# One more chunk pair of the first feed-forward layer by seven block products, with the low parts before it on VectorE

**Profile.** One profiled execution on the slowest core, in us unless ns is written; L12 is line 12 of the kernel. 1 busy time (PEld: TensorE's weight loads), 2 busy tenths in 40 slices (PEclk: granted clock), 3 DMA queues, 4 the chain that ended last, 5 costly groups with the idle time before them and its releaser, 6 DMA issues.

```text
span 292.7 us, 4528 instructions; the slowest of 8 cores (292.1 to 292.7 us)
## 1 busy us (share of the span) xinstructions
PE 288.2 (98%) x1686; PEld 253.5 (87%) x1686; DVE 188.0 (64%) x345; ACT 180.0 (62%) x355; POOL 151.5 (52%) x83
## 2 busy tenths in 40 slices
PE   8999999999999999999999999999999999999996
PEld 8998888998989898878988898888989898878785
DVE  3888994789595637854565756367646448366763
ACT  2466337565655656264877768667776768685841
POOL 3637436733414123433669495937956474479400
PEclk9999999999999999999999999999999999999999
DMA  6975502534322237204174657474757456248911
GB/s 149 316 236 161 180 11 92 154 115 135 118 87 86 92 123 218 71 0 144 54 200 119 203 158 240 133 198 128 226 149 197 160 157 205 72 153 257 255 54 36
DMA packets 12405, 42.75 MB, mean 146 GB/s; under 512 B 1376, under 2 KB 1632, under 8 KB 12384
## 3 DMA queue, kind: packets, MB, share of 16 engines
q1 hardware_dynamic: 12384, 42.47, 48.3%
HBM read 42.21 MB, written 0.26 MB: 145 GB/s over the span
## 4 chain that ended last, share of the span: by engine, by line
PE 91%; ACT 3%; DMA 2%; DVE 1%; POOL 1%; issue 1%; ACTq 0%
PE bank L1164 17%; PE bank L1166 17%; PE bank L1165 17%; PE bank L1268 5%; PE bank L1267 5%; PE bank L1266 5%; PE bank L1389 3%; PE bank L1424 3%; PE bank L1429 2%; PE bank L1425 2%; DMA raw<-w_gu_dram 2%; PE bank L1436 2%; PE bank L1221 2%; PE bank L1404 1%; PE bank L1412 1%; PE bank L1348 1%
## 5 line engine op out<-in xcount | busy, mean ns | idle before, releaser
L471 POOL TENSOR_TENSOR wq_lo<-raw,wq_hi 128x1024 fp32r<-128x1024 f32 x15 | 36.0, 2421 | 34.9 <-ACT wq_hi L566 28.2
L471 POOL TENSOR_TENSOR gu_lo<-raw,gu_hi 128x1024 fp32r<-128x1024 f32 x10 | 27.6, 2773 | 21.9 <-ACT gu_hi L566 21.8
L1164 PE MATMUL bank<-d_hi,h_hi 128*128 128x512 f32 (+1 forms) x72 | 28.4, 394 | 0.0
L1165 PE MATMUL bank<-d_lo,h_hi 128*128 128x512 f32 (+1 forms) x72 | 27.7, 385 | 0.0
L1166 PE MATMUL bank<-d_hi,h_lo 128*128 128x512 f32 (+1 forms) x72 | 27.7, 384 | 0.0
L676 ACT ACTIVATE scores<-scores,neg_max 128x512 f32<-128x512 f32 (+3 forms) x32 | 17.7, 557 | 6.3 <-DVE neg_max L983 6.2
L1000 DVE TENSOR_TENSOR pt_lo<-bank,pt_hi 128x512 fp32r<-128x512 f32 (+2 forms) x24 | 13.2, 554 | 12.5 <-ACT pt_hi L685 12.3
L983 DVE CUSTOM_DVE_ANT_0 scores<-bank,dist 128x512 f32<-128x512 f32 (+3 forms) x32 | 14.3, 485 | 9.7 <-PE bank L1166 9.7
L471 POOL TENSOR_TENSOR c_lo<-raw,c_hi 128x1024 fp32r<-128x1024 f32 x4 | 10.0, 2502 | 17.1 <-ACT c_hi L566 17.1
L1164 PE MATMUL bank<-wv_hi,n_hi 128*128 128x256 f32 x64 | 18.1, 284 | 0.0
L1165 PE MATMUL bank<-wv_lo,n_hi 128*128 128x256 f32 x64 | 18.1, 283 | 0.0
(11 more groups left out here) (242 smaller groups left out, 988.0 us busy)
## 6 DMA issues: line engine op xcount, KB each, us to landing
raw<-w_gu_dram SPq DMA_DIRECT2D x23, 512.0 KB, 4.8
raw<-w_q_dram SPq DMA_DIRECT2D x16, 512.0 KB, 4.5
raw<-w_o_dram SPq DMA_DIRECT2D x16, 512.0 KB, 5.3
raw<-w_d_dram SPq DMA_DIRECT2D x14, 512.0 KB, 5.0
raw<-w_v_dram SPq DMA_DIRECT2D x4, 512.0 KB, 3.9
raw<-w_k_dram SPq DMA_DIRECT2D x4, 512.0 KB, 4.3
x_others<-x_dram SPq DMA_DIRECT2D x3, 256.0 KB, 6.6
raw<-w_gu_dram SPq DMA_DIRECT2D x2, 256.0 KB, 4.7
```

What stands on the lines that cost most here:

```text
L471: pool.tensor_tensor(lo, raw[w % RING][:, :], f(hi), ALU.subtract).then_inc(low_pool_done, 1)
L1164: pe.matmul(dst, w_hi, m_hi, start=first, stop=False)
L1165: pe.matmul(dst, w_hi, m_lo, start=False, stop=False)
```

**Starting point.**

| what | value |
|---|---|
| median of 3 runs | 295.15 us |
| the profiled execution, its own time | 294.68 us |
| its span in the trace (slowest core) | 292.7 us |
| spans of the 8 cores | 292.1 to 292.7 us |
| granted TensorE clock, every core | 1.000 |
| TensorE (PE) busy | 288.2 us (98%) |
| VectorE (DVE) busy | 188.0 us (64%) |
| ScalarE (ACT) busy | 180.0 us (62%) |
| GpSimd (POOL) busy | 151.5 us (52%) |
| chain that ended last, TensorE's share | 91% |
| TensorE's waits between 10 and 160 us | one, of 0.4 us |

**Reference program.**

```python
x = x + 0.5 * ffn(layernorm(x))              # x: 2 x 512 x 512, f32
x = x + attention(layernorm(x), w_qkv, w_o)  # 32 query heads, 8 KV heads, head size 128, causal, distance bias
x = x + 0.5 * ffn(layernorm(x))
# ffn: nx = x * rsqrt(mean(x*x) + 1e-5) * ln_w
#      (silu(nx @ gate.T) * (nx @ up.T)) @ down.T      gate, up: 1792 x 512, down: 512 x 1792
```

**Patch.** Chunk pair 2 (chunks 4 and 5) joins the pairs made by seven products. In the order of a pair's products, number 2 of gate and up moves from fifth place to second, ahead of the down products; pair 2's other products run without down products at their end. VectorE takes over the low parts of gate/up panels 2 to 4, of every down panel and of pair 2's first mixed weights. On VectorE, gating a chunk and making its low part become separate calls with other work between them, and on ScalarE likewise silu and high part. The two output-projection panels of head group 0 are loaded two rounds earlier, with their low parts on GpSimd. The second layer takes its pairs in order 0, 1, 2. Left out below: four index renames in waits of `high` (WINO[3] to WINO[-1], WINO[2] to WINO[-2]).

```diff
@@ -43,15 +43,15 @@
 WARM_KEEP = 6
 
 
-WINO = [3, 4, 5, 6]
+WINO = [2, 3, 4, 5, 6]
 WINO_CHUNKS = [2 * p + e for p in WINO for e in range(2)]
 PLAIN = [c for c in range(NC) if c not in WINO_CHUNKS]
-MIX = [("g", 1), ("u", 1), ("g", 6), ("u", 6), ("g", 7), ("u", 7), ("g", 5), ("u", 5), ("g", 2), ("u", 2),
+MIX = [("g", 1), ("u", 1), ("g", 2), ("u", 2), ("g", 6), ("u", 6), ("g", 7), ("u", 7), ("g", 5), ("u", 5),
        ("g", 4), ("u", 4), ("g", 3), ("u", 3)]
 
 
 FFN1_START = [("gu", 0), ("gu", 1), ("gu", 2), ("d", 0)]
-FFN1_STEP = {0: [("gu", 3)], 1: [("gu", 4), ("d", 1)], 2: [("gu", 5)], 3: [("gu", 6), ("d", 2)], 4: [("gu", 7)],
+FFN1_STEP = {0: [("gu", 3)], 1: [("gu", 4)], 2: [("d", 1)], 3: [("gu", 5)], 4: [("gu", 6), ("gu", 7), ("d", 2)],
              6: [("gu", 8), ("gu", 9), ("d", 3)], 8: [("gu", 10), ("gu", 11), ("d", 4)],
              10: [("gu", 12), ("gu", 13), ("d", 5)],
              12: [("q", 0, 0), ("d", 6), ("q", 0, 1), ("v", 0), ("k", 0)]}
@@ -82,8 +82,8 @@
     queries = [("q", g, 0), ("q", g, 1)] if g < NG else [("o", NG - 1, 0), ("o", NG - 1, 1)] if g == NG else []
     if i == NG - 2:
         queries = [("o", i, 1)]
-    outs = [("o", i, 0), ("o", i, 1)] if 0 <= i < NG - 2 else []
-    keys = [("k", g // 2)] if g % 2 == 0 and g < NG else []
+    outs = [("o", i, 0), ("o", i, 1)] if 0 < i < NG - 2 else []
+    keys = [("k", g // 2)] if g % 2 == 0 and g < NG else [("o", 0, 0), ("o", 0, 1)] if i == -2 else []
     values = [("v", g // 2)] if g % 2 == 0 and g < NG else []
     if i == NG - 1:
         values = [("gu2", 2, 0), ("gu2", 2, 1), ("d2", 2)]
@@ -93,7 +93,7 @@
 
 
 
-PAIRS2 = [2, 1, 0] + list(range(3, NPAIR))
+PAIRS2 = list(range(NPAIR))
 HELD2 = [0, 1]
 BUFFER2 = [(HELD2 + [2, 3])[s % 4] for s in range(NPAIR)]
 FFN2_FIRST = [("gu2", 3, 0), ("gu2", 3, 1)]
@@ -116,7 +116,8 @@
 NUMBER = {panel: w for w, panel in enumerate(STREAM)}
 
 
-LOW_ON_DVE = ({("gu", 1), ("d", 0)} | {("gu", 2 * p + 1) for p in WINO} | {("d", 3), ("d", 4), ("d", 5), ("d", 6), ("q", 0, 1), ("k", 0)} | {("o", g, 1) for g in range(NG - 2)} |
+LOW_ON_DVE = ({("gu", c) for c in range(1, 5)} | {("gu", 2 * p + 1) for p in WINO} | {("d", n) for n in range(NPAIR)} |
+              {("q", 0, 1), ("k", 0)} | {("o", g, 1) for g in range(1, NG - 2)} |
               {("gu2", s, 1) for s in range(3, NPAIR)} | {("d2", s) for s in range(2, NPAIR)})
 
 
@@ -261,14 +262,14 @@
         x_others = place("x_others", [P, QT - 1, D], F32, o_at)
 
         mix_bytes = 7 * pair_bytes // 2
-        mix_at = [wq_at, wq_at + mix_bytes]
+        mix_at = [wq_at + mix_bytes, wq_at]
         c_hi = [place(f"c_hi{n}", [P, 2, 2, KT, P], F32R, mix_at[n]) for n in range(2)]
         c_lo = [place(f"c_lo{n}", [P, 2, 2, KT, P], F32R, mix_at[n] + pair_bytes) for n in range(2)]
         s12_hi = [place(f"s12_hi{n}", [P, 2, 2, 2, P], F32R, mix_at[n] + 2 * pair_bytes) for n in range(2)]
         s12_lo = [place(f"s12_lo{n}", [P, 2, 2, 2, P], F32R, mix_at[n] + 5 * pair_bytes // 2) for n in range(2)]
         s4_hi = [place(f"s4_hi{n}", [P, 2, 2, P], F32R, mix_at[n] + 3 * pair_bytes) for n in range(2)]
         s4_lo = [place(f"s4_lo{n}", [P, 2, 2, P], F32R, mix_at[n] + 13 * pair_bytes // 4) for n in range(2)]
-        t_at = mix_at[1] + mix_bytes
+        t_at = mix_at[0] + mix_bytes
         t_hi = place("t_hi", [P, 4, 2, 2 * P], F32R, t_at)
         t_lo = place("t_lo", [P, 4, 2, 2 * P], F32R, t_at + pair_bytes)
         assert t_at + 2 * pair_bytes <= work_at
@@ -494,16 +495,13 @@
                 pool.tensor_tensor(s12_lo[b][:, :, :, :, :], s12[:, :, :, :, :], f(s12_hi[b][:, :, :, :, :]),
                                    ALU.subtract).then_inc(s12_low_done, 1)
 
-            low(("gu", 2))
-            for c in range(NC):
-                for panel in FFN1_STEP.get(c, []):
-                    if panel == ("gu", 2 * WINO[1]):
-                        pool.wait_ge(t_low_done, 2)
+            for pair in WINO:
+                if pair == WINO[0]:
+                    pool.wait_ge(t_low_done, 2)
+                for panel in FFN1_STEP[2 * pair]:
                     low(panel)
-                if c == 3:
-                    s12_low(WINO[0])
-                elif c // 2 + 1 in WINO[1:] and c % 2 == 0:
-                    s12_low(c // 2 + 1)
+                if pair != WINO[-1]:
+                    s12_low(pair + 1)
             rstd_of(QT, 1)
             rstd_of(QT + 1, 1)
 
...
@@ -580,10 +578,11 @@
                         src = psum[:, :].rearrange("p (k t r) -> p k t r", k=KT, t=QT)[:, ks, :, :]
                         act.copy(by_block(n_hi)[:, ks, :, a, :], src).then_inc(n_hi_done, 1)
 
-            def ffn_step(c):
-
+            def ffn_silu(c):
                 act.wait_ge(gu_done, plain_count(c))
                 act.activation(silu[c % 2][:, :], ffn_g[c % 2][:, :], ACT.Silu).then_inc(silu_done, 1)
+
+            def ffn_high(c):
                 act.wait_ge(h_done, c + 1)
                 act.copy(h_hi[c % HELD][:, :], hf[c % 2][:, :]).then_inc(h_hi_done, 1)
 
@@ -610,6 +609,8 @@
                 act.wait_ge(mixed_done, mixed(pair, "u", 1))
                 act.wait_ge(h_done, 2 * pair)
                 act.copy(mix_y("u"), mix_x("u")).then_inc(mix_copied, 1)
+                act.wait_ge(mixed_done, mixed(pair, "g", 2))
+                act.activation(silu_pair[:, 0, EARLY], mix_x("g"), ACT.Silu).then_inc(mix_silu_done, 1)
                 high(panels[0])
                 act.wait_ge(mixed_done, mixed(pair, "g", 6))
                 act.copy(silu_pair[:, 1, EARLY], mix_y("g")).then_inc(mix_copied, 1)
@@ -628,8 +629,6 @@
                 else:
                     high(panels[2])
                     high(panels[3])
-                act.wait_ge(mixed_done, mixed(pair, "g", 4))
-                act.activation(silu_pair[:, 0, EARLY], mix_x("g"), ACT.Silu).then_inc(mix_silu_done, 1)
                 act.wait_ge(mixed_done, mixed(pair, "g", 3))
                 act.activation(silu_pair[:, 0, LATE], mix_y("g"), ACT.Silu).then_inc(mix_silu_done, 1)
                 act.wait_ge(mix_added, made_before(pair, 4) + 3)
@@ -712,14 +711,21 @@
                 if c in WINO_CHUNKS[0::2]:
                     mix_unit(c // 2, FFN1_STEP[c])
                 elif c in PLAIN:
-                    ffn_step(c)
-                    for panel in FFN1_STEP.get(c, []):
-                        high(panel)
+                    ffn_silu(c)
                     if c == 1:
+                        high(("gu", 4))
+                    elif c == 2:
+                        high(("d", 1))
+                    elif c == 3:
+                        high(("gu", 5))
+                    ffn_high(c)
+                    if c == 0:
+                        high(("gu", 3))
+                    elif c == 1:
                         tokens_high()
-                    elif c == 3:
+                    elif c == 2:
                         sums_high(WINO[0], 0)
-                    elif c == 4:
+                    else:
                         sums_high(WINO[0], 1)
             act.activation(table_warm[:, 1:2], half_power[:, 0:1], ACT.Exp).then_inc(table_loaded, 1)
 
@@ -844,12 +850,14 @@
                 dve.wait_ge(high_done, w)
                 dve.tensor_tensor(lo, raw[w % RING][:, :], f(hi), ALU.subtract).then_inc(low_dve_done, 1)
 
-            def ffn_step(c):
+            def ffn_gate(c):
                 dve.wait_ge(silu_done, plain_count(c))
                 if c >= 2:
 
                     dve.wait_ge(h_lo_done, c - 1)
                 dve.tensor_tensor(hf[c % 2][:, :], ffn_u[c % 2][:, :], silu[c % 2][:, :], ALU.mult).then_inc(h_done, 1)
+
+            def ffn_low(c):
                 dve.wait_ge(h_hi_done, c + 1)
                 dve.tensor_tensor(h_lo[c % HELD][:, :], hf[c % 2][:, :], f(h_hi[c % HELD][:, :]),
                                   ALU.subtract).then_inc(h_lo_done, 1)
@@ -873,6 +881,11 @@
                 dve.tensor_tensor(s4[:, :, :, :], first[:, :, 2:, :], s12[:, 1, :, :, :],
                                   ALU.subtract).then_inc(sums_done, 1)
 
+            def first_s12_low():
+                dve.wait_ge(sums_high_done, 1)
+                dve.tensor_tensor(s12_lo[0][:, :, :, :, :], s12[:, :, :, :, :], f(s12_hi[0][:, :, :, :, :]),
+                                  ALU.subtract).then_inc(s12_low_done, 1)
+
             def s4_low(pair):
                 b = WINO.index(pair) % 2
                 dve.wait_ge(sums_high_done, made_before(pair, 2) + 2)
@@ -885,17 +898,19 @@
                 dve.wait_ge(n_lo_done, rows_to(2 * n + 1))
                 dve.tensor_tensor(out[:, :, :], f(n_hi[:, :, tokens]), f(n_lo[:, :, tokens]), ALU.add).then_inc(n_full, 1)
 
-            def mix_tokens():
+            def mix_tokens(part):
                 b11, b21 = n_early[:, 0:2, :], n_early[:, 2:, :]
                 b12, b22 = n_late[:, 0:2, :], n_late[:, 2:, :]
                 t1, t2, t3, t4 = (t_full[:, n, :, :] for n in range(4))
-                dve.wait_ge(n_full, 2)
```

(97 more changed lines are left out.)

**Effect.** Change in run time: +0.98%.

| | before | changed |
|---|---|---|
| median, us | 295.04 (4 runs) | 297.97 (4 runs, 297.59 to 298.07) |
| ratio, 95% interval | | 1.0098, 1.0084 to 1.0112 |
| profiled execution: slowest core's span, us | 292.7 | 296.2 |
| spans of the 8 cores, us | 292.1 to 292.7 | 294.3 to 296.2 |
| granted TensorE clock by core | 1.000 on all | 0.993, 0.999, 0.994, 1.000, 0.994, 0.999, 0.993, 0.994 |

The change costs 1.0%, about 2.9 us. One of the four runs before took 316.29 us, in a slower state that the chip sometimes falls into, and such runs are left out of every ratio here. Five of the eight cores have a mean clock of 0.993 or 0.994 and spans of 295.1 to 296.2 us; the three with 0.999 or 1.000 take 294.3 to 294.5 us.

The account below looks back on a forecast made before the run. The prediction took TensorE to bound the kernel where the change acts, so saved work and new waits count in full. Its terms, -1.0 + 1.2 + 1.8 = +2.0 us, gave 297.0 us, range 294.3 to 299.0.

Parts of the forecast that it names:

- Matmuls saved: Pair 2's products on TensorE: 48 matmuls of 512 columns become 84 of 256, 11.0 us to 10.0, so -1.0 us.
- First wait: TensorE at pair 2's product 2 (asked at 37.4) waits for ScalarE's copy (38.6), queued behind chunk 3's gating: +1.2 us.
- Second wait: TensorE at pair 3's product 2 waits for ScalarE's copy behind pair 2's chores, with no down products between: +1.8 us.
- stretched VectorE operations as harmless: Freeing GpSimd removes VectorE's stretched operations (2.58 us against 1.2), but these held up nothing on TensorE.
- The moved output panels: Loads and the moved output panels should fit in idle time; no time was counted for them.
- The way to the other side: VectorE and ScalarE hide both waits' chains, only the matmuls saved remain: 294.1 us; no separate chance given.

**Why the prediction was right in its direction and where its sum was off.**

The forecast was 297.0 us, slower within 2%, range 294.3 to 299.0; measured was 297.97. **The main cause of the slowdown is the new wait of TensorE between pair 2 and pair 3, with the fall of the clock behind it.** With one set of 12 down products moved between these pairs and nothing else altered, the kernel took 294.34 us instead of 297.97, and the change was 0.35% faster than the kernel before instead of 1.0% slower. With the wait left and only filled, by 16 extra matmuls whose results are not needed, it took 296.84.

Term by term:

- **Matmuls saved, forecast -1.0 us.** By start-to-start distances, 48 of 512 columns take 48 x 0.2275 = 10.92 us and 84 of 256 take 84 x 0.12 = 10.08: -0.84 us. The forecast had 11.0 and 10.0, 0.08 us off on each side.
- **First wait, for the copy behind pair 2's first product, forecast +1.2 us.** It was there, and behind the chain that was named (VectorE's list up to chunk 3's gating, then ScalarE), but cost 0.5 us on the slowest core. Part of the error is the forecast's own sum: VectorE free at 18.0 and then 8 operations of 1.2 us and 15 of 0.6 give 36.6, not the 37.0 that it wrote, and so a copy at 38.2 and a wait of 0.8. In the trace the gating ended at 36.83 and the copy at 38.27, and TensorE asked at 37.8 and not at 37.4, since chunk 2 had started at 22.70 on that core. A difference of two long chains inherits the error of both. With the copy made half a microsecond earlier this wait was gone, and the kernel took 297.24 us instead of 297.97.
- **Second wait, between pairs 2 and 3, forecast +1.8 us.** The mechanism was right: ScalarE's chores for the finished pair stood ahead of the copy, with no down products to hide them. It measured 2.25 us. The chores ended 3.36 us behind pair 2's last product (52.52 to 55.88), 0.53 us later than the 2.83 that the forecast took from the kernel before. VectorE's last gating ahead of them is longer by as much, 1.22 us instead of 0.7, and ends 0.55 us after a GpSimd operation does; no run took this stretch alone away, so it is read from the rows. The forecast spoke of stretched VectorE operations as harmless, which was true of where they had stood and not of where the new order put one.
- **The clock, not in the forecast.** This is the step that failed: the sum counted a wait as over when TensorE went on again. On five of eight cores the granted clock then fell to 0.50, which is 1.2 GHz, for about 3 us; core 0 took 5.84 us for work that takes 4.28 at full clock. That is +1.56 us, and the metric is the slowest core. With the wait filled, no core fell in any of four executions. In the four executions of the changed kernel five, four, two and five cores had the fall, so the slowest core always did. The Trainium skill, "TensorE: Matmul & The Clock Gate", section "Wait — 56ns, not 53.3ns?", gives 426.7 ns from start to start for 512 columns on a cold array; the slow stretch here (starts at 59.02 and 59.45, 0.43 us apart) agrees.
- **A third wait, not in the forecast.** It is for h_lo ahead of the last down products; the stretch from pair 6's last products to the first scores became 0.95 us longer. The new order puts 10 instead of 12 of the 14 products behind the down products, and the work of the other engines at the pair's end starts later against it: GpSimd's low part of the value panel started 2.27 us ahead of the end of the pair's last product before (core 5, 109.54 against 111.81) and 0.83 us ahead in the changed kernel (113.17 against 114.00), a shift of 1.44 us, which is two products of 0.72. The last gating then took 1.78 us instead of 0.92. With GpSimd's operation held back, or VectorE's low part of a query panel moved behind the gating, the wait was gone. That the order of products is the cause is read from these rows; no run put it back alone.
- **The moved output panels, forecast as neutral.** They are worth -0.9 us: a wait for k_lo and a gap behind it went. As the only change to the kernel before, they gave 293.75 us against 295.2.

With the measured sizes: -0.84 + 0.5 + 2.25 + 1.56 + 0.95 - 0.9 = +3.5 us, and the slowest spans differ by 296.2 - 292.7 = 3.5 us. The last two sizes are read on core 5, the others on core 0, and chunk 2 starts up to 0.5 us earlier or later from core to core, so the sum is good to about half a microsecond. It is the sum for one pair of executions, whose own times differ by 3.3 us; the medians differ by 2.9. The forecast's +2.0 came close partly by luck. Its three terms measured +1.9 together, but only because a first wait 0.7 us too long made up for a second wait 0.45 us too short and a saving 0.16 us too large. The three terms that it did not have (+1.56, +0.95, -0.9) add up to another +1.6.

The way to the other side that was named (both chains hidden, 294.1 us) is nearly what the kernel with the moved down products reached, 294.34, but by another sum: there the first wait and the one for h_lo remain (0.4 and 0.7 us by the profile, 0.5 and 0.95 lost), and the panels' 0.9 us is in it.

Open is what VectorE's taking over of the low parts is worth by itself; no run undid it alone.

**What to carry to other kernels.**

When TensorE is full, a reordering is judged by what stands between a product and the next one that needs its result carried over by another engine: the 12 down products between two pairs are 2.7 us of work behind which ScalarE's chores were hidden, and their absence there cost 3.6 us, more than four times the 0.84 that the seven products saved. Count a wait of a full TensorE with what comes behind it: here 2.25 us of waiting brought another 1.56 us of half clock, and the slowest of eight cores paid it in all four executions. When an operation moves between GpSimd and VectorE, look at which operations it will run beside in the new order, not only at its own duration.

**What the runs showed of the hardware.**

- The same wait (2.1 us, the same neighbours) left the granted clock at 1.00 on three cores and took it to 0.50 on five, and other cores in the next execution. After a wait of 1.8 us for a normalisation, with GpSimd's low part of the value panel held back, it fell on one core out of eight in the profiled execution. With the 2.1 us filled by matmuls on data already there, no core fell. The fall is not certain: with the copy behind pair 2's first product made earlier and the 2.1 us wait still in the program, one of six executions had no core below 0.999. Nor is it bound to these waits: in 3 of 36 executions of the kernel before exactly one core showed a mean clock of 0.993 or 0.994, and these took 296.19 to 297.45 us where the medians are 295.2 and 295.3.
- Every stretched VectorE operation looked at here has its inputs in SBUF and ends 0.3 to 0.6 us after a GpSimd operation ends: the gating, 1.77 us beside GpSimd and 0.69 without; the normalisation, with one input of 512 columns in SBUF, 2.58 against 0.53. One that reads a bank keeps its duration beside GpSimd (0.42 us for 256 columns, at 51.38 in the changed kernel, inside GpSimd's operation of 50.74 to 53.73). The Trainium skill, "SBUF — State Buffer", section "Who interferes with whom", says that a VectorE operation with two SBUF inputs, or in a mode that uses two ports, and a GpSimd operation that reads SBUF exclude each other for a whole instruction; the gating's two durations agree. The normalisation has one such input, and no row here shows whether it ran in a mode of two ports.
